# Loading the batch tiles through GpSimd's queue, one key chunk later, in a transformer layer on eight cores

### Which function is being tuned?

```python
def attn(x, q_heads, k_heads, v_heads, output_proj):      # x: 2 x 8192 x 1024
    proj = lambda W: (x @ W.T).reshape(B, S, 16, 64).transpose(0, 2, 1, 3)
    q, k, v = proj(q_heads), proj(k_heads), proj(v_heads)
    scores = einsum('bhqd,bhkd->bhqk', q, k) / sqrt(64)
    scores = where(triu(ones((S, S), bool), k=1), -inf, scores)
    out = einsum('bhqk,bhkd->bhqd', softmax(scores), v)
    return out.transpose(0, 2, 1, 3).reshape(B, S, 1024) @ output_proj.T

def ffn(x, W1, b1, W2, b2):                               # W1: 4096 x 1024
    q = lambda W: clip(round(W / (mean(abs(W)) + 1e-5)), -1, 1)
    return relu(x @ q(W1).T + b1) @ q(W2).T + b2

x = x + layernorm(attn(layernorm(x), ...))
x = x + layernorm(ffn(layernorm(x), ...))
```

### Which lines change?

The load of a batch tile is issued by GpSimd instead of SyncE. In the key/value loop the tiles are recorded ahead of the odd key chunks instead of the even ones, and the steps that load the value weights (all used up in the first iteration) ahead of the even ones.

```diff
         def ln1b_tile(t):
...
-                O("sync", lambda e, t=t, xa=xa: e.dma_start(
+                O("gpsimd", lambda e, t=t, xa=xa: e.dma_start(
                     out=xa, in_=xb_d[t * 128:(t + 1) * 128, :]), writes=[xb[sl]], dma=True)
                 ln_tile(xa, la, [xb[sl]], [lno[sl]], sl)
                 O("gpsimd", lambda e, t=t, la=la: e.dma_start(
...
             for kc in range(8):
-                if wv_steps and kc % 2 == 1:
+                if wv_steps and kc % 2 == 0:
                     for _ in range(4):
                         if wv_steps:
                             wv_steps.pop(0)()
-                if kc % 2 == 0 and tt + 4 < S // 512:
+                if kc % 2 == 1 and tt + 4 < S // 512:
                     ln1b_tile(4 * (tt + 4) + kc // 2)
```

### Where does the old version spend its time?

How to read it: one execution, slowest core, us unless ns; L and a number is a source line. 1 busy time by engine, 2 the same in 40 slices (tenths; PEclk the granted TensorE clock), 3 DMA queues, 4 the chain that set the end, 5 groups by cost and what they waited for, 6 DMA issues and landing times.

```text
span 3545.7 us, 39797 instructions; the slowest of 8 cores (3527.1 to 3545.7 us)
## 1 busy us (share of the span) xinstructions
PE 2426.1 (68%) x10022; PEld 854.7 (24%) x10122; DVE 762.8 (22%) x1294; ACT 1451.0 (41%) x2401; POOL 588.6 (17%) x1508
## 2 busy tenths in 40 slices
PE   1456665665685475777577766667777775988984
PEld 0122222222231121222122211212222222433432
DVE  2320122112100013121311122232222003242241
ACT  1222221222224453777377666467777772000000
POOL 0000111111112132211201122222221002010011
PEclk9878878887897557777688787788888887999997
DMA  5454434444433232444244344344444222445434
GB/s 176 131 144 126 124 117 130 127 115 122 108 85 70 60 83 57 108 106 107 52 112 115 91 122 120 87 113 134 133 127 123 58 58 75 151 132 145 146 116 157
DMA packets 434254, 395.78 MB, mean 112 GB/s; under 512 B 308593, under 2 KB 308593, under 8 KB 434034
## 3 DMA queue, kind: packets, MB, share of 16 engines
q1 hardware_dynamic: 371058, 248.22, 27.7%
q10 hardware_dynamic: 36864, 67.13, 6.7%
q0 software_dynamic: 26112, 77.89, 6.3%
HBM read 277.51 MB, written 84.15 MB: 102 GB/s over the span
## 4 chain that ended last, share of the span: by engine, by line
PE 46%; DMA 15%; ACT 13%; issue 10%; DVE 6%; POOL 5%; SPq 4%; ACTq 1%; POOLq 0%; DVEq 0%
PE oa_ps L703 13%; DMA kfm<-kevac_sb 6%; PE oa_ps L842 6%; PE oa_ps L591 6%; PE sc_ps L667 5%; ACT expT_sb L687 4%; PE sc_ps L863 3%; PE op_ps L667 3%; PE op_ps L743 2%; POOL expT_sb L692 2%; DMA xb_sb<-x_batch 2%; ACT kevac_sb L687 2%; PE sc_ps L573 2%; ACT expT_sb L681 2%; PE sc_ps L421 2%
## 5 line engine op out<-in xcount | busy, mean ns | idle before, releaser
L687 ACT ACTIVATE expT_sb<-sc_ps 128x1024 bf16<-128x1024 f32 x581 | 575.8, 1036 | 158.7 <-PE sc_ps L667 121.8
L703 PE MATMUL oa_ps<-expT_sb,vband_sb 128*65 128x512 bf16 (+13 forms) x1710 | 518.3, 392 | 147.8 <-POOL expT_sb L692 103.5
L667 PE MATMUL sc_ps<-qu_sb,kband_sb 64*128 64x512 bf16 (+13 forms) x1710 | 335.6, 409 | 144.1 <-ACT expT_sb L687 86.9
L573 PE MATMUL sc_ps<-fm_sb,wA_sb 128*128 128x512 bf16 x1004 | 258.1, 415 | 160.9 <-ACT kevac_sb L578 159.5
L687 ACT ACTIVATE kevac_sb<-op_ps 128x1024 bf16<-128x1024 f32 x283 | 293.5, 1037 | 113.4 <-PE op_ps L667 97.1
L591 PE MATMUL oa_ps<-wB_sb,fm_sb 128*128 128x512 bf16 x1003 | 258.2, 419 | 103.9 <-ACT vstage_sb L597 86.5
L703 PE MATMUL oa_ps<-kevac_sb,vband_sb 128*65 128x512 bf16 (+13 forms) x850 | 260.0, 393 | 68.4 <-POOL kevac_sb L692 51.9
L681 ACT ACTIVATE expT_sb<-sc_ps 128x224 bf16<-128x224 f32 (+12 forms) x548 | 190.5, 357 | 128.1 <-PE sc_ps L667 34.6
L667 PE MATMUL op_ps<-qu_sb,kband_sb 64*128 64x512 bf16 (+13 forms) x850 | 177.7, 409 | 83.7 <-ACT kevac_sb L687 37.0
L703 PEld LDWEIGHTS oa_ps<-expT_sb,vband_sb 128*65 128x65 bf16 x1710 | 135.7, 120 | 388.2 <-issue 377.6
L692 POOL TENSOR_TENSOR expT_sb<-expT_sb,dmask_sb 128x32 bf16<-128x32 bf16 x676 | 170.5, 254 | 337.5 <-ACT expT_sb L687 212.8
(11 more groups left out here) (97 smaller groups left out, 2488.7 us busy)
## 6 DMA issues: line engine op xcount, KB each, us to landing
vband_sb<-vtm SPq DMA_DIRECT2D x160, 260.0 KB, 4.3
kband_sb<-kfm SPq DMA_DIRECT2D x160, 256.0 KB, 3.2
xb_sb<-x_batch SPq DMA_DIRECT2D x64, 512.0 KB, 4.4
qscr_sb<-w1T ACTq DMA_DIRECT2D x128, 256.0 KB, 4.1
qscr_sb<-w2T ACTq DMA_DIRECT2D x128, 256.0 KB, 4.0
vtm<-vstage_sb POOLq DMA_DIRECT2D x64, 260.0 KB, 2.4
ln1b<-lno_sb POOLq DMA_DIRECT2D x64, 256.0 KB, 2.6
kfm<-kevac_sb POOLq DMA_DIRECT2D x128, 128.0 KB, 2.1
```

The source lines that it names most:

```text
L573: O("tensor", lambda e, kc=kc, dc=dc, fs=fs, pa=pa: e.matmul(pa, wA_sb[:, dc * 1024 + kc * 128: dc * 1024 + (kc + 1) * 128], fm_sb[:, (fs ...
L667: sl=sl, qoff=qoff, pp=pp: e.matmul(pp[:, h2 * 512 + qoff:(h2 + 1) * 512], kband_sb[64 * h2: 64 * h2 + 64, sl * 1024 + (kb % 8) * 128: sl ...
L687: O("scalar", lambda e, pp=pp, ee=ee: e.activation(ee, pp, AF.Exp, scale=0.125), reads=pbufs, writes=ebufs)
L703: sp=(kb == nkb - 1): e.matmul(oa_ps[0:65, h2 * 512 + qoff:(h2 + 1) * 512], vband_sb[:, sl * 1040 + (kb % 8) * 130 + h2 * 65: sl * 1040 + ...
```

### How fast was the old version?

| | before |
|---|---|
| time, median of 2 runs | 3589.46 us (3565.65 to 3613.27) |
| the profiled execution's own time | 3547.22 us |
| its span (slowest core) | 3545.7 us |
| PE busy | 2426.1 us (68%) |
| ACT busy | 1451.0 us (41%) |
| DVE busy | 762.8 us (22%) |
| POOL busy | 588.6 us (17%) |
| mean granted clock, by core | 0.806 to 0.820 |

### What was expected?

ScalarE, not TensorE, was taken to bound the key/value iteration before; after, serial rounds of load, normalisation and stores. 3589 us plus 133 (key/value stage) and 48 (query stage) gave 3770 us, range 3680 to 3840.

### Did it help?

Change in run time: +5.0%.

| | before | after |
|---|---|---|
| time, median | 3566.78 us (10 runs) | 3734.34 us (11 runs) |
| the profiled execution's own time | 3547.22 us | 3727.33 us |
| its span (slowest core) | 3545.7 us | 3725.8 us |
| first key matmul, median of the eight cores | 309.9 us | 353.1 us |
| first attention-times-value matmul, median of the eight cores | 1089.8 us | 1273.8 us |

The ratio of after to before is 1.050, with a 95% interval of 1.047 to 1.053: slower, by some 178 us. Some executions, of the experiments too, were slowed by a lower granted clock on a die; the medians of the table take them in and so differ by only 168 us, while the ratios leave them out.

A forecast was written before the change was run, and what follows sets the result against it.

The forecast's parts named there:

- One round: Key/value stage, per tile: load issue and landing, normalisation and two key stores in turn take 12.7 us.
- From the first key matmul to the last key copy: Key/value iteration: serial tile rounds stretch this span to 48.6 us instead of 37.5.
- the 11 us per iteration of the forecast: Key/value stage: 11 us more in each of 12 iterations that also normalise tiles, 133 us together.
- The query stage: Query projection: the load's prefetch is lost for 16 tiles at an estimated 3 us, some 48 us.
- The likeliest case: Whole kernel: 3589 us plus 133 and 48 gives 3770 us; slower by over 2% had chance 0.87.
- The strongest rival: Key/value stage: normalisation never holds ScalarE, 16.8 us kept in 12 iterations, 200 us less; faster by over 2%: 0.05.

### Why was the prediction right?

The forecast was 3770 us with a range of 3680 to 3840, and the kernel took 3734 us. The main cause is the order in which GpSimd issues. With the load on its in-order queue, behind the key store of the chunk before and ahead of the store of its own normalised tile, no load is issued ahead, and each of 48 tiles in the key/value stage pays load, normalisation and two key stores in turn. In the iteration read, the first such round, from one load's issue to the next, takes 13.8 us and the next two 12.0; over the second to the twelfth iteration the medians are 14.2 and 12.1. The decisive number comes from a base in which each transposing load is four plain ones (it leaves out the transposition): with the same loads on the same queue, each issued one tile earlier, the kernel took 3457 to 3462 us, where both edits on that base took 3761 us or more.

- *One round was put at 12.7 us; it is 12.0.* It was added up from the rows before: issue and landing of the load, normalisation, two key stores. Between 838.91 and 850.93 us of the trace after, 4.0 us go to the first statistics (the forecast had 0.54 + 4.4, and counted the issue twice, as the landing time starts with it), 4.6 to the odd key store, 2.9 to the even one (its wait is 2.31 us, not 2.06), and 0.5 to the next load. The first round of an iteration takes 13.8 us, as its load lands later. It goes out while SyncE's queue issues the transposes: the 11 loads of this stage for which that holds landed after 4.9 to 6.9 us, the other 37 after 3.6 to 4.6, among them the very first, which also follows a key store but has no transposes beside it (4.2 us). The two misses nearly cancel.
- *From the first key matmul to the last key copy: 48.6 us was forecast, 48.0 was measured, 37.5 before.* From one iteration's last value store to the next one's, the mean of the second to the twelfth iteration rose from 51.7 to 62.7 us: the 11 us per iteration of the forecast, which made it 133 us over 12. The stage grew by 141 us (779.7 to 920.7 in the median core), as the first iteration, which also loads and converts the value weights, lost 16 us: its last value store came 87.9 us after the first key matmul instead of 71.5.
- *The query stage, in which the other 16 tiles are made, was to lose 48 us by an estimate of 3 us for each; it lost 43.* With those 16 loads put back on SyncE's queue the key/value stage began at 311.8 us, as before (309.9), and the kernel took 3688 to 3694 us, about 40 us less than with both edits.
- *The likeliest case was 36 us high.* It was added to 3589 us, the median of two runs that lay 48 us apart; in ten runs the median before is 3567 us. The forecast difference, 181 us, stands against a measured 178. That it came so close is in part luck: the key/value stage was put 8 us too low, the query stage 5 us too high, and what follows them, on which the forecast said nothing, took some 6 us less.
- *The strongest rival fell.* By it the loads land while GpSimd waits anyway, the first key store of an iteration goes out 16.8 us earlier, and that is kept, for 3390 us. But VectorE waited for every one of the 64 loads, for 764 us in all, where it had waited for 32 of them, for 514 us. The earlier start was there: the first key store went out 3.1 us into the iteration instead of 19.9. The serial rounds behind it cost more than it gave: from the first key matmul to the last key copy it took 48.0 us instead of 37.5.
- *Of the two edits, the queue did it.* On the base with plain loads, moving the load to GpSimd's queue alone took 3765 to 3768 us, as much as both edits; recording the tiles ahead of the odd chunks alone took 3588 to 3594 us, below the base's 3640 us. The place is thus no loss by itself.

The Trainium skill, "DMA: Bandwidth & Descriptors", section "Anatomy of one DMA — SWDGE (gpsimd) path", says that a DMA's semaphore wait is spent on the issuing sequencer, before the DMA goes out, and not in the DMA engines. The trace agrees: the store of a normalised tile leaves GpSimd idle for 7.48 us, and the next load goes out only after it and the two key stores, without a wait of its own.

### What carries over to other kernels?

Moving a DMA to a quieter queue is a move into that engine's program order: look at what stands just ahead of and behind it there, and at what those wait for. A load that is recorded next to its own consumers, on the queue that stores their results, loses its lead although there are two buffers for it; record it one tile ahead, in the other buffer, and the same queue can serve it well (3457 to 3462 us instead of 3761 or more, with plain loads). To price such a move, add up one round of the new serial chain from the rows and multiply, instead of counting the stall that goes away.

### What did the runs show that was not expected?

- A load of 512 KB did not land later through GpSimd's queue: 4.1 us in the median against 4.4 through SyncE's, although an issue there takes 542 ns instead of 328. The two medians are not of like loads: before, two went out back to back behind the transposes, after, one at a time. The Trainium skill, "DMA: Bandwidth & Descriptors", section "Issuing engine by pattern", holds the path of SyncE and ScalarE to be generally faster; the issue times agree with that, and the landing times of these two traces do not show it.
- Plain loads in quarters are no cheaper for the issuing queue than transposing ones: 32 of them held it 15.8 us, where the eight transposing ones that they stand for held it 11.2 us (from 734.30 to 745.48 us in the timeline before).
